# Routed experts: gated slot results added to the output rows by an accumulating indirect DMA

### What is the reference?

```python
xt = x.reshape(B * S, H)
sh_mid = jax.nn.gelu(jnp.einsum('th,ehd->ted', xt, Wsh_up), approximate=False)
shared_out = jnp.einsum('ted,edh->th', sh_mid, Wsh_down)
probs = jax.nn.softmax(xt @ W_router, axis=-1)
top_v, top_i = jax.lax.top_k(probs, K_TOP)
gate = jnp.sum(jax.nn.one_hot(top_i, E_rt, dtype=xt.dtype) * top_v[..., None], axis=1)
rt_mid = jax.nn.gelu(jnp.einsum('th,ehd->ted', xt, Wrt_up), approximate=False)
routed_out = jnp.einsum('ted,edh->th', rt_mid * gate[:, :, None], Wrt_down)
return (shared_out + routed_out).reshape(B, S, H)
```

### What was edited?

The result rows of a slot are multiplied by their gates when VectorE copies them out of PSUM, and GpSimd adds them to the output tensor in HBM by an indirect DMA with `compute_op=ALU.add`, five slots behind the gather (`BEHIND`). For that the rows with the shared part are stored to the output at the end of `router_stage`, the plan carries each lane's gate (in three bf16 parts, exact when summed) beside its token number, and lanes without a token point at 128 extra rows behind the real ones, which the host drops. The gather and the scatter take their indices from `slot_token` directly. The slot results' scratch tensor, the fetch-back, the combination and the final store are gone.

```diff
+        IDS = 5
+        raw_left = split.raw[:, 4:8, :].rearrange("p n m -> p (n m)").bitcast(BF16)
+        slot_ids = [raw_left[:, 0:NT * IDS * SLOTS].rearrange("p (j n s) -> p j n s", j=NT, n=IDS),
+                    sb("slot_ids", [P, NT, IDS, SLOTS], BF16)]
...
+            out = io["out"].rearrange("(n p) d -> p n d", p=P)
+            sp.wait_ge(pads_set, 1)
+            sp.dma_start(kept.xn_dram[T:T + P, :], zero_rows[:, :]).then_inc(pads_stored, 16)
+            sp.dma_start(io["out"][T:T + P, :], zero_rows[:, :]).then_inc(kept.out_started, 16)
...
+            sp.wait_ge(pads_stored, 16)
+            for g in range(NG):
+                sp.wait_ge(row_added, g * GT + GT)
+                part = slice(g * GT, (g + 1) * GT)
+                sp.dma_start(out[:, part, :], kept.x[:, part, :]).then_inc(kept.out_started, 16)
...
+            def split_gates():
+
+                for n in range(3):
+                    left = gate if n == 0 else gate_left
+                    on(dve.tensor_copy(gate_part[:, n], left[:, :, :]))
+                    if n < 2:
+                        on(dve.tensor_tensor(gate_left[:, :, :], left[:, :, :], gate_part[:, n], ALU.subtract))
...
-                slot_hot = slot_ids[:, c, :, 1, :]
+                slot_hot = slot_ids[c][:, :, 1, :]
                 on(dve.tensor_tensor(slot_hot, along(slot_no[:, :], NT, 1), along(first[:, c], SLOTS, 2), ALU.is_equal))
-                on(dve.tensor_scalar(slot_ids[:, c, :, 0, :], slot_hot, row_no[:, 0:1], None, ALU.mult))
-                dve.tensor_tensor(slot_hot, slot_hot, along(tile_no[:, :], SLOTS, 2), ALU.mult).then_inc(ids_hot, 1)
+                step.tick(dve.tensor_tensor(slot_ids[c][:, :, 0, :], slot_hot, along(row_off[:, c], SLOTS, 2), ALU.mult))
+                for n in range(3):
+                    last = step.tick(dve.tensor_tensor(slot_ids[c][:, :, 2 + n, :], slot_hot,
+                                                       along(gate_part[:, n, c], SLOTS, 2), ALU.mult))
+                dve.wait_ge(plan, last)
+                dve.tensor_tensor(slot_hot, slot_hot, along(tile_off[:, :], SLOTS, 2), ALU.mult).then_inc(ids_hot, 1)
...
             dve.wait_ge(ids_filled, 1)
-            on(dve.tensor_copy(id_part[:, :], plan_bank[:, 0:SLOTS]))
-            on(dve.scalar_tensor_tensor(kept.slot_token[:, :], plan_bank[:, SLOTS:2 * SLOTS], float(P), id_part[:, :],
-                                        ALU.mult, ALU.add))
+
+            step.tick(dve.tensor_scalar(id_part[:, :], plan_bank[:, 0:SLOTS], pad_no[:, 0:1], None, ALU.add))
+            on(dve.tensor_copy(kept.slot_gate[:, :], plan_bank[:, 2 * SLOTS:3 * SLOTS]))
+            step.tick(dve.scalar_tensor_tensor(kept.slot_token[:, :], plan_bank[:, SLOTS:2 * SLOTS], float(P), id_part[:, :],
+                                               ALU.mult, ALU.add))
+            for n in (3, 4):
+                on(dve.tensor_tensor(kept.slot_gate[:, :], kept.slot_gate[:, :], plan_bank[:, n * SLOTS:(n + 1) * SLOTS],
+                                     ALU.add))
...
-                    done = pe.matmul(plan_bank[:, 0:2 * SLOTS], lane_hot[:, c, j], flat(slot_ids[:, c, j]),
+                    done = pe.matmul(plan_bank[:, 0:IDS * SLOTS], lane_hot[:, c, j], flat(slot_ids[c][:, j]),
...
     AHEAD = 2
-    SETS = 4
+    BEHIND = 5
...
-            out = io["out"].rearrange("(n p) d -> p n d", p=P)
-
-            def store(j, i, r):
-                sp.wait_ge(added, j + 1)
-                sp.dma_start(out[:, bass.ds(j, 1), :], kept.x[:, bass.ds(j, 1), :]).then_inc(out_stored, 16)
-
-            tiles(sp, store)
-            sp.wait_ge(out_stored, 16 * NT)
-
         @block.gpsimd
         def _(pool):
-            def fetch(s, i):
-                wait_count(pool, fetched[i], (s - i) * 8)
-                pool.tensor_copy(index[i][:, :], kept.slot_token[:, bass.ds(s, 1)]).then_inc(indexed, 1)
-                pool.wait_ge(indexed, s + 1)
-                wait_alone(pool, turned, s - 1, kept.passed)
-                pool.indirect_dma_start(rows[:, i, :], None, kept.xn_dram, bass.IndirectOffsetOnAxis(index[i][:, :], 0)
-                                        ).then_inc(fetched[i], 16)
-
-            def fetch_back(j, i, r):
-
-                wait_count(pool, added, j - SETS + 1)
-                for c in range(2):
-                    pool.tensor_copy(pick_index[i][c][:, :], kept.route_row[:, c, bass.ds(j, 1)]).then_inc(pick_indexed, 1)
-                wait_alone(pool, pick_indexed, 2 * j + 2, kept.passed)
-                for c in range(2):
-                    pool.indirect_dma_start(picks[:, i, c, :], None, kept.y_dram, bass.IndirectOffsetOnAxis(pick_index[i][c][:, :], 0)
-                                            ).then_inc(picks_fetched[i], 16)
-
-            slots(pool, fetch)
-
-            pool.wait_ge(y_stored[0], 16 * ((SLOTS + 1) // 2))
-            pool.wait_ge(y_stored[1], 16 * (SLOTS // 2))
-            tiles(pool, fetch_back)
+            def fetch(s):
+                wait_count(pool, turned, s - 1)
+                pool.indirect_dma_start(rows[:, s % 2, :], None, kept.xn_dram,
+                                        bass.IndirectOffsetOnAxis(kept.slot_token[:, s:s + 1], 0)).then_inc(fetched[s % 2], 16)
+
+            def add_to_out(s):
+
+                pool.wait_ge(y_ready, s + 1)
+                wait_count(pool, scattered, 16 * s)
+                pool.indirect_dma_start(io["out"], bass.IndirectOffsetOnAxis(kept.slot_token[:, s:s + 1], 0), y[:, s % 2, :],
+                                        None, compute_op=ALU.add).then_inc(scattered, 16)
+
+            fetch(0)
+            fetch(1)
+            pool.wait_ge(kept.out_started, 16 * (NG + 1))
+            for s in range(2, SLOTS + BEHIND):
+                if s < SLOTS:
+                    fetch(s)
+                if s >= BEHIND:
+                    add_to_out(s - BEHIND)
+            pool.wait_ge(scattered, 16 * SLOTS)
...
-            def store(s, i):
-                act.wait_ge(y_ready, s + 1)
-                act.dma_start(kept.y_dram[bass.ds(s * P, P), :], y[:, i, :]).then_inc(y_stored[i], 16)
...
             def result(s, i):
                 dve.wait_ge(y_filled, s + 1)
-
-                stored = (s - i) * 8
-                wait_count(dve, y_stored[i], stored)
-                dve.tensor_copy(y[:, i, :], y_bank[i][:, :]).then_inc(y_ready, 1)
+                wait_count(dve, scattered, 16 * s - 16)
+                dve.tensor_scalar(y[:, i, :], y_bank[i][:, :], kept.slot_gate[:, bass.ds(s, 1)], None, ALU.mult
+                                  ).then_inc(y_ready, 1)
...
-            def add(j, i, r):
-
-                row = kept.x[:, bass.ds(j, 1), :].rearrange("p o d -> p (o d)")
-                dve.wait_ge(picks_fetched[i], r * 32 + 32)
-                dve.scalar_tensor_tensor(row, picks[:, i, 0, :], kept.route_gate[:, 0, bass.ds(j, 1)], row,
-                                         ALU.mult, ALU.add).then_inc(half, 1)
-                dve.wait_ge(half, j + 1)
-                dve.scalar_tensor_tensor(row, picks[:, i, 1, :], kept.route_gate[:, 1, bass.ds(j, 1)], row,
-                                         ALU.mult, ALU.add).then_inc(added, 1)
...
-    kept.xn_dram = nc.dram_tensor("xn_scratch", [T, D], F32).ap()
-    kept.y_dram = nc.dram_tensor("y_scratch", [SLOTS * P, D], F32).ap()
+
+    kept.xn_dram = nc.dram_tensor("xn_scratch", [T + P, D], F32).ap()
     kept.slot_token = mem.sb("slot_token", [P, SLOTS], I32)
     kept.slot_expert = mem.sb("slot_expert", [P, SLOTS], I32)
-    kept.route_row = mem.sb("route_row", [P, 2, NT], I32)
-    kept.route_gate = mem.sb("route_gate", [P, 2, NT])
+    kept.slot_gate = mem.sb("slot_gate", [P, SLOTS])
+    kept.out_started = mem.sem("out_started")
     router_stage(nc, kept, io)
     routed_stage(nc, kept, io)
 
```

More of the change, by code:

```diff
@@ L1538, in router_stage @@
         expert_no, slot_no, lane_no = sb("expert_no", [P, E1]), sb("slot_no", [P, SLOTS]), sb("lane_no", [P, P])
-        tile_ends, tile_no, row_no = sb("tile_ends", [P, NT + 1]), sb("tile_no", [P, NT]), sb("row_no", [P, 1])
+        tile_ends, row_no = sb("tile_ends", [P, NT + 1]), sb("row_no", [P, 1])
         keep = sb("keep", [P, E1, NT])
@@ L1552, in router_stage @@
         lane_hot = split.raw[:, 0:4, :].rearrange("p n m -> p (n m)").bitcast(BF16).rearrange("p (c j l) -> p c j l", c=2, j=NT)
-        slot_ids = sb("slot_ids", [P, 2, NT, 2, SLOTS], BF16)
+        IDS = 5
+        raw_left = split.raw[:, 4:8, :].rearrange("p n m -> p (n m)").bitcast(BF16)
+        slot_ids = [raw_left[:, 0:NT * IDS * SLOTS].rearrange("p (j n s) -> p j n s", j=NT, n=IDS),
+                    sb("slot_ids", [P, NT, IDS, SLOTS], BF16)]
         id_part = sb("id_part", [P, SLOTS])
+        gate, gate_left = sb("gate5", [P, 2, NT]), sb("gate5_left", [P, 2, NT])
+        gate_part = sb("gate5_part", [P, 3, 2, NT], BF16)
+        row_off = sb("row_off", [P, 2, NT])
```

(37 more changed lines are left out.)

### Where does the old version spend its time?

The page is one execution under the profiler, slowest core; times in us unless marked ns, Lnnn a source line. Parts: engine busy times, 40 slices in busy tenths (PEclk is TensorE's granted clock), DMA queues, the critical chain, the costliest instruction groups (busy, mean ns, idle before and its releaser), DMA issues. The chain is left out here.

```text
span 1237.2 us, 14901 instructions
## 1 busy us (share of the span) xinstructions
PE 942.9 (76%) x4163; PEld 732.4 (59%) x4165; DVE 739.3 (60%) x1251; ACT 458.9 (37%) x837; POOL 385.0 (31%) x384
## 2 busy tenths in 40 slices
PE   1256747689999999975997886957999699999800
PEld 1144536467777777754775774746777466776500
DVE  7878786647777777766434767866248133333234
ACT  2322313137777777762334543423231011111100
POOL 5200000017777777863000003032000222323175
PEclk9968778789999999996997997978999799999955
DMA  6110000021222112202001200032000895333266
GB/s 215 49 34 15 19 1 1 0 98 49 93 93 93 70 69 93 93 8 86 1 0 60 69 1 35 1 122 84 1 1 1 324 355 178 128 126 131 98 201 206
DMA packets 37254, 102.15 MB, mean 83 GB/s; under 512 B 5136, under 2 KB 6160, under 8 KB 34640
## 3 DMA queue, kind: packets, MB, share of 16 engines
q1 hardware_dynamic: 21152, 64.63, 14.3%
q0 software_dynamic: 6320, 20.71, 5.8%
q10 hardware_dynamic: 9744, 16.34, 3.6%
HBM read 80.82 MB, written 20.84 MB: 82 GB/s over the span
## 5 line engine op out<-in xcount | busy, mean ns | idle before, releaser
L758 POOL TENSOR_TENSOR expert_hid<-expert_prod,expert_gates 128x512 f32<-128x512 f32 x128 | 212.3, 1663 | 72.5 <-DVE expert_prod L825 71.4
L825 DVE TENSOR_TENSOR expert_prod<-up,expert_relu 128x512 f32<-128x512 f32 x128 | 88.2, 689 | 70.6 <-ACT expert_relu L787 70.6
L2023 DVE COPY slot_y<-y 128x512 f32<-128x512 f32 x47 | 32.5, 691 | 130.9 <-PE y L2081 130.9
L782 ACT ACTIVATE expert_relu<-gate 128x512 f32<-128x512 f32 x128 | 76.7, 599 | 68.0 <-PE gate L61 68.0
L816 DVE TENSOR_TENSOR expert_hidp_lo<-expert_hid,expert_hidp_hi 128x512 fp32r<-128x512 f32 x128 | 95.9, 750 | 0.1
L2073 PE MATMUL up<-w_rt_up,slot_xt 128*128 x376 | 90.7, 385 | 0.0
L2081 PE MATMUL y<-w_rt_down,slot_mid_t 128*128 x188 | 88.4, 593 | 0.6 <-ACT slot_mid_t L1991 0.6
L586 PE MATMUL turn<-ident,xn 128*128 128x128 f32 x128 | 28.7, 398 | 75.4 <-DVE xnt_lo L480 42.2
L775 ACT ACTIVATE expert_hidp_hi<-expert_hid 128x512 fp32r<-128x512 f32 x128 | 80.1, 626 | 3.9 <-POOL expert_hid L758 1.9
L1964 POOL DMA_INDIRECT slot_rows<-xn_scratch,slot_index x47 | 45.9, 977 | 112.5 <-PE turn L2059 82.1
L787 ACT ACTIVATE expert_relu<-expert_relu 128x512 f32<-128x512 f32 x128 | 79.7, 623 | 0.1
(11 more groups left out here) (324 smaller groups left out, 2533.3 us busy)
## 6 DMA issues: line engine op xcount, KB each, us to landing
expert_gates<-gate_scratch SPq DMA_DIRECT2D x16, 1024.0 KB, 5.4
y_scratch<-slot_y ACTq DMA_DIRECT2D x47, 256.0 KB, 2.0
w_rt_up<-in_wrt_up SPq DMA_DIRECT2D x16, 512.0 KB, 6.1
w_rt_down<-in_wrt_down SPq DMA_DIRECT2D x16, 512.0 KB, 7.7
expert_raw<-in_experts SPq DMA_DIRECT2D x16, 384.0 KB, 3.1
x_rows<-in_x SPq DMA_DIRECT2D x4, 1024.0 KB, 5.3
ctx_t<-in_ctx_t SPq DMA_DIRECT2D x4, 1024.0 KB, 5.0
ctx_raw<-in_ctx_t SPq DMA_DIRECT2D x4, 1024.0 KB, 4.9
```

The costliest lines, as they stand in the source:

```text
L758: pool.tensor_tensor(hid[:, m % 4], prod[:, m % 2], gates[:, i, g * GW:(g + 1) * GW], ALU.mult).then_inc(hid_ready, 1)
L782: act.activation(relu[:, m % 2], gate_bank[m % 2][:, :], ACT.Relu).then_inc(relu_done, 1)
L825: dve.tensor_tensor(prod[:, m % 2], up_bank[m % 2][:, :], relu2[:, m % 2], ALU.mult).then_inc(prod_ready, 1)
```

### How fast was the old version?

| what | value |
|---|---|
| time, median of 3 | 1236.16 us |
| profiled execution: its time, its span | 1238.95 us, 1237.2 us |
| PE busy | 942.9 us (76%) |
| DVE busy | 739.3 us (60%) |
| ACT busy | 458.9 us (37%) |
| POOL busy | 385.0 us (31%) |
| HBM read, written | 80.82 MB, 20.84 MB |

### What did the forecast say?

TensorE set the pace before, at 4.10 us a slot; a serial scatter chain would after. First result in SBUF near 993, 47 scatters at 5.1 us are 240 us, the start adds 15 us: 1248 us, between 1195 and 1315.

### Did it help?

Run time went up by 3.3%.

| what | before | after |
|---|---|---|
| time, median | 1235.72 us (4 runs, 1233.91 to 1239.96) | 1276.54 us (4 runs, 1275.54 to 1281.13) |
| ratio | | 1.0333, 95% interval 1.0295 to 1.037 |
| profiled span | 1237.2 us | 1273.8 us |
| HBM read, written | 80.82, 20.84 MB | 72.43, 21.36 MB |
| PE, POOL busy | 942.9, 385.0 us | 959.4, 413.0 us |

The kernel is slower by 3.3%, although it moves less data by the profile's count.

What follows compares the result with a forecast made beforehand.

Steps and rivals of the forecast that it cites:

- the restart between a landing and the next scatter's issue: Scatter chain: some 0.3 us pass from one scatter's landing to the next issue, part of 5.1 us a slot.
- the end of the kernel behind the last landing: After the last scatter: no time added; the sum stops with 47 scatters and the start's extra, at 1248 us.
- That TensorE sets the pace before, with 64.5 us behind the last slot: Routed stage before: TensorE takes 4.10 us a slot; the last 64.5 us, fetch-back, combination and store, all go away.
- That the chain takes over once a link is longer than TensorE's slot: Routed stage after: serial scatters hold TensorE back once slower than 4.10 us a slot; expected 5.1, band 4.1 to 6.5.
- The landing of an accumulating scatter: Each adding scatter: 3.8 us from issue to landing as for a gather, plus 1 us to read the output rows.
- The start, about 8 us a link under the weight loads, 15 us in all: First five or six scatters, under the weight loads: about 8 us each, some 15 us more in all.
- The planning and the early store: Before the first slot: more VectorE products, wider planning matmuls and the output's initial store add about 10 us.
- The named way to the other side: Scatter chain: adding nearly free, scatter keeps 3.8 us, chain runs at 4.1 us; about 1196 us; faster by over 0.5%: 0.38.

### Why the prediction had the direction and the mechanism right and the size wrong

**The main cause.** The scatters into the output are one serial chain, each waiting for the landing of the one before, and a link of it, from one issue to the next, takes 5.63 us where TensorE needs 4.10 us a slot. That stretches the stage from the first gather to the last result from 209.8 to 286.8 us, +77.0, and the planning adds 9.1; the tail, fetch-back, combination and store, gives back only 49.5. The sum is the 36.6 us between the spans, and the kernel goes from 1235.72 to 1276.54 us. With every second scatter sent to another tensor, so that it need not wait for the one just before, the same accumulating transfers let the slot fall back to 4.10 us and the kernel took 1198.56 us (it leaves out the addition of that tensor). With the scatters writing instead of adding, under the same waits, it took 1203.93 us. With four result tiles instead of two it stayed at 1276.14 us.

The prediction was 1248 us between 1195 and 1315, with 0.54 on slower. The measured time lies in the range, but the forecast loss was 12 us and the real one 41 us. The step that failed is one term of the sum, the restart between a landing and the next scatter's issue: put at 0.3 us, measured at 0.80 us. A second, smaller one is the end of the kernel behind the last landing, which the sum put at nothing and which takes 4.9 us.

**That TensorE sets the pace before, with 64.5 us behind the last slot: right.** The whole tail did go. What the sum did not have is that something stands in its place: from the last result in SBUF to the end the changed kernel takes 15.0 us, of which some 10 are the last two scatters (the last is issued at 1263.96 and lands after 4.9 us, at 1268.9) and 4.9 us pass between that landing and the end of the span. The prediction let the kernel end with the last link. This is 5 us of the miss. What fills it is in the traces: GpSimd's sequencer closes its part of the program with a DRAIN. In the changed kernel it starts after the last landing; in the kernel before it started at 1228.1 us, when the last fetch-backs had been handed over, and ran beside the last additions and stores, so that it cost nothing. The instruction in both traces, after and then before (ns min/median/max, first and last start us):

```profile
L1925 POOLq DRAIN  x1: 4552/4552/4552, 1269.1 to 1269.1; - x1
```

```profile
L1888 POOLq DRAIN  x1: 8349/8349/8349, 1228.1 to 1228.1; - x1
```

**That the chain takes over once a link is longer than TensorE's slot: right.** The link's length was called the unknown. At 5.63 us it holds TensorE back, and with two scatters in flight the same slot took TensorE's 4.10 us.

**The landing of an accumulating scatter, put at 3.8 us for a gather plus 1 us for the read: right, 4.8 us, though by luck.** The parts are others, and their errors cancel. A scatter that only writes lands 2.65 to 2.72 us after issue, 1.1 us under the first term, and the add brings 2.1 us, 1.1 us over the second: a longer issue on GpSimd (1.59 us against 0.99) and about 1.5 us in the transfer.

**The restart, put at 0.3 us: wrong, and the largest part of the miss.** From a landing to the next scatter's issue 0.80 us pass (1139.70 to 1140.50), most of it one piece of 0.76 us. The prediction named no row for its 0.3 us; in the trace that is the gap between two issues in a row, a scatter and the gather behind it. The price stood in the trace of the kernel before, on the same engine, in front of its fetch-back transfers, where a semaphore instruction of GpSimd's sequencer (POOLq) stands just ahead of the transfer. Its chain of waits, 1186 to 1200 us:

```profile
1191.67 0.02 POOLq L101
1191.68 0.76 issue
...
1195.48 0.02 POOLq L101
1195.50 0.76 issue
```

That GpSimd sat idle is not what makes the price. In the changed kernel it was idle for 3.16 us ahead of this gather and issued it 0.26 us after TensorE's transposes, by the chain of waits:

```profile
991.44 0.45 PE turn L2044 x4
991.90 0.26 issue
992.15 0.95 POOL slot_rows L1976
```

and in the run whose scatters only write it waited 2.93 us for VectorE's result and issued the scatter 0.27 us after it. The 0.76 us shows where the wait that ends last is an instruction of its own in the sequencer (here L92, the wait for the scatter before). Whether a wait placed otherwise would bring the 0.80 us of a link down was not tried.

With 0.8 in place of 0.3 the link is 5.6 us instead of 5.1. The 41 links from 1033.61 to the last issue at 1263.96 took 230.4 us, where the sum had 209.1: 21 us of the 29 us that were missed. The end makes 5 us more, and the median of the runs lies 2.7 us above the profiled span, which the sum took for the time.

**The start, about 8 us a link under the weight loads, 15 us in all: right.** The first scatter is issued at 993.41, and five links later, at 1033.61, the loads have left the queue: 8.04 us each, (8.04 - 5.1) x 5 = 14.7 us over the link that the sum had.

**The planning and the early store, +10 us: right, 9.1 us.** Four VectorE products of 0.94 us where one of 0.43 us was, for both choices, put VectorE behind TensorE, which waits 3.3 us for `x_rows` just ahead of the last rows. TensorE's next eight matmuls then take 0.63 to 0.69 us instead of 0.40 us, and from the first planning matmul to the slot list it takes 4.1 us instead of 2.1. The early store of the output costs nothing that shows: the last of its four parts is issued at 967.10 and lands 4.3 us later, about when the weight loads are issued (971.17), and TensorE's first matmul comes 7.25 us after the first gather, against 7.27 us before. No run left the store out.

The named way to the other side, that the add costs the transfer almost nothing and the chain keeps TensorE's pace, came with 1196 us. With the add taken out the kernel took 1203.93 us, so that branch was sized well; it failed only on its condition, since the add costs 2.1 us a link.

Why the chain can't simply be dropped: one token has two experts, so two neighbouring slots may add to the same output row. The Trainium skill's page "DMA: Bandwidth & Descriptors", section "Rules for kernel authors", says that an accumulating DMA reads its destination and writes it later with nothing holding the bytes in between, so that another's write can be lost, and that one has to wait for the earlier DMA's semaphore. No run here shows a lost addition, since every run that adds kept the order for every row. The same page's section on the anatomy of one DMA on the GpSimd path fits a plain transfer as 2.0 us plus its bytes over 436 GB/s, which for 256 KB is an estimate of 2.6 us; the 2.65 to 2.72 us of a scatter that only writes agree, a gather's 3.3 us in the steady part of the kernel before lie 0.7 us above it, and the adding scatter's 4.8 us far above.

### What carries over to other kernels?

Where adding DMAs may touch the same rows and so have to follow one another, the price of one is not its bandwidth but its full round trip: landing after issue plus the restart of the issuing engine. Compare that sum (here 5.63 us) with the step of the engine that sets the pace (4.10 us) before moving a tail into the loop; N times the difference is what the loop pays. Take the restart from a place in the trace where the same engine waits in the same form, here by a semaphore instruction ahead of the DMA, and not from two issues in a row. Look for a way to have two chains on separate destinations if the link is too long. And ask what follows the last transfer: work that used to run beside the end of an engine's program can come to stand behind it.

### What did the runs show of the hardware that was not expected?

- The issue of an indirect DMA on GpSimd takes 1.59 us when it adds and 0.99 us when it doesn't, at the same 128 rows.
- The add takes the 16 DMA engines about 1.3 us more for 256 KB (2.95 against 1.61 us for a slot's gather and scatter), though the count of bytes doesn't show it: the HBM reads of the changed kernel fell by 8.39 MB, just the 32 gathers of 256 KB that went, and the reads of the output by 47 adding scatters are not in it.
- From a semaphore instruction of its own in GpSimd's sequencer to the start of the indirect DMA that it holds up 0.71 to 0.76 us pass, in the kernel before and in the changed one; after a wait for TensorE or VectorE that stands in no such record 0.26 to 0.27 us, and 0.30 us between two indirect DMAs without a wait. What makes the difference was not tried.
- GpSimd's sequencer ends with a DRAIN of 4.55 us in the changed kernel, 4.59 us with every second scatter on another tensor, 7.74 us with scatters that only write, and 8.35 us in the kernel before. Behind a last scatter it all counts: the changed kernel ends 4.9 us after its last landing, the kernel before, whose last act was a store of SyncE, under 1 us. What the length of the DRAIN depends on stays open.
